# Four steps of weight quantization in each attention block, in place of two

## The diff under test

The number of quantization steps that each attention block runs goes from 2 to 4. Items, their order, the two places for pieces and the queues stay as they are. The 257 items are through after 65 blocks that have such steps, where it took 130.

```diff
                     if wo_steps:
                         wo_steps.pop(0)()
                 else:
-                    quant_step(2)
+                    quant_step(4)
                 if ln3_q:
                     ln3_q.pop(0)()
```

## What the kernel has to compute

```python
x = x + _layernorm(attn(_layernorm(x)))         # x: (2, 8192, 1024), 16 heads of 64, causal
x = x + _layernorm(ffn(_layernorm(x)))

def _quantize(W):
    gamma = jnp.mean(jnp.abs(W))                # over the whole matrix
    return jnp.clip(jnp.round(W / (gamma + EPS)), -1.0, 1.0)
Wq1 = _quantize(W1)                             # W1: (4096, 1024)
Wq2 = _quantize(W2)                             # W2: (1024, 4096)
h = jax.nn.relu(jnp.einsum('bsd,fd->bsf', x, Wq1) + b1)
out = jnp.einsum('bsf,df->bsd', h, Wq2) + b2
```

## Baseline

| what | value |
|---|---|
| measured time, median of 2 runs | 3514.91 us (3512.29 to 3517.53) |
| time of the profiled execution | 3502.7 us |
| its span, slowest core (core 5) | 3501.1 us |
| spans of the 8 cores | 3489.6 to 3501.1 us |
| TensorE matmuls busy | 2433.8 us, 70% |
| ScalarE busy | 1462.0 us, 42% |
| VectorE busy | 763.6 us, 22% |
| GpSimd busy | 587.7 us, 17% |
| mean granted TensorE clock | 0.82 of full speed |
| absolute sums on VectorE, first and last start | 1240.2 and 1984.4 us |
| quantizing passes on VectorE, first and last start | 1997.4 and 2700.0 us |

### One profiled run, no edit

How to read it: one execution, slowest core, us unless ns; L and a number is a source line. 1 busy time by engine, 2 the same in 40 slices (tenths; PEclk the granted TensorE clock), 3 DMA queues, 4 the chain that set the end, 5 groups by cost and what they waited for, 6 DMA issues and landing times.

```text
span 3501.1 us, 39959 instructions; the slowest of 8 cores (3489.6 to 3501.1 us)
## 1 busy us (share of the span) xinstructions
PE 2433.8 (70%) x10122; PEld 852.8 (24%) x10122; DVE 763.6 (22%) x1294; ACT 1462.0 (42%) x2417; POOL 587.7 (17%) x1508
## 2 busy tenths in 40 slices
PE   0348566666587567777777767677777786988984
PEld 0113122222232122222222212222222222433432
DVE  0430112211200013111321222332222003142141
ACT  2122222122223555666576766477667772000000
POOL 0100111111112232111211132322222002010011
PEclk9879787888798657777787777788888888999997
DMA  6454443443332223333243344354444223545434
GB/s 188 118 153 98 152 119 118 131 127 119 122 99 84 76 78 84 98 99 98 73 116 104 101 122 113 86 141 130 123 131 119 57 59 91 150 130 142 144 118 159
DMA packets 436559, 399.98 MB, mean 114 GB/s; under 512 B 308849, under 2 KB 308849, under 8 KB 436338
## 3 DMA queue, kind: packets, MB, share of 16 engines
q1 hardware_dynamic: 373362, 252.42, 27.9%
q10 hardware_dynamic: 36864, 67.13, 6.3%
q0 software_dynamic: 26112, 77.89, 6.2%
HBM read 281.70 MB, written 84.15 MB: 104 GB/s over the span
## 4 chain that ended last, share of the span: by engine, by line
PE 45%; DMA 16%; ACT 13%; issue 10%; DVE 7%; POOL 5%; SPq 3%; ACTq 1%; POOLq 0%; DVEq 0%
PE oa_ps L708 13%; DMA kfm<-kevac_sb 6%; PE oa_ps L857 6%; PE oa_ps L595 5%; PE sc_ps L672 5%; ACT expT_sb L692 4%; PE sc_ps L878 3%; DMA wq<-qp_sb 3%; DMA xb_sb<-x_batch 3%; PE op_ps L672 2%; POOL expT_sb L697 2%; PE op_ps L750 2%; ACT kevac_sb L692 2%; DMA qscr_sb<-wqT 2%; SPq L357 2%
## 5 line engine op out<-in xcount | busy, mean ns | idle before, releaser
L692 ACT ACTIVATE expT_sb<-sc_ps 128x1024 bf16<-128x1024 f32 x581 | 576.9, 1036 | 194.6 <-PE sc_ps L672 104.0
L708 PE MATMUL oa_ps<-expT_sb,vband_sb 128*65 128x512 bf16 (+13 forms) x1710 | 526.3, 398 | 145.0 <-POOL expT_sb L697 103.1
L672 PE MATMUL sc_ps<-qu_sb,kband_sb 64*128 64x512 bf16 (+13 forms) x1710 | 337.2, 409 | 126.9 <-ACT expT_sb L692 90.6
L577 PE MATMUL sc_ps<-fm_sb,wA_sb 128*128 128x512 bf16 x1024 | 263.4, 418 | 157.6 <-ACT kevac_sb L582 157.6
L692 ACT ACTIVATE kevac_sb<-op_ps 128x1024 bf16<-128x1024 f32 x283 | 293.4, 1037 | 117.3 <-PE op_ps L672 47.2
L595 PE MATMUL oa_ps<-wB_sb,fm_sb 128*128 128x512 bf16 x1024 | 254.7, 412 | 97.6 <-ACT vstage_sb L601 81.7
L708 PE MATMUL oa_ps<-kevac_sb,vband_sb 128*65 128x512 bf16 (+13 forms) x850 | 261.4, 395 | 67.2 <-POOL kevac_sb L697 51.2
L672 PE MATMUL op_ps<-qu_sb,kband_sb 64*128 64x512 bf16 (+13 forms) x850 | 177.9, 410 | 97.5 <-ACT kevac_sb L692 47.9
L686 ACT ACTIVATE expT_sb<-sc_ps 128x224 bf16<-128x224 f32 (+12 forms) x548 | 190.7, 357 | 125.7 <-POOL expT_sb L697 24.8
L708 PEld LDWEIGHTS oa_ps<-expT_sb,vband_sb 128*65 128x65 bf16 x1710 | 136.9, 121 | 384.3 <-issue 373.4
L697 POOL TENSOR_TENSOR expT_sb<-expT_sb,dmask_sb 128x32 bf16<-128x32 bf16 x676 | 169.5, 252 | 327.8 <-ACT expT_sb L692 198.1
(11 more groups left out here) (97 smaller groups left out, 2537.7 us busy)
## 6 DMA issues: line engine op xcount, KB each, us to landing
vband_sb<-vtm SPq DMA_DIRECT2D x160, 260.0 KB, 3.8
kband_sb<-kfm SPq DMA_DIRECT2D x160, 256.0 KB, 2.9
xb_sb<-x_batch SPq DMA_DIRECT2D x64, 512.0 KB, 4.8
qscr_sb<-w1T ACTq DMA_DIRECT2D x128, 256.0 KB, 3.7
qscr_sb<-w2T ACTq DMA_DIRECT2D x128, 256.0 KB, 3.8
vtm<-vstage_sb POOLq DMA_DIRECT2D x64, 260.0 KB, 2.4
ln1b<-lno_sb POOLq DMA_DIRECT2D x64, 256.0 KB, 2.4
kfm<-kevac_sb POOLq DMA_DIRECT2D x128, 128.0 KB, 2.0
```

The lines of the kernel that those rows point to most:

```text
L577: O("tensor", lambda e, kc=kc, dc=dc, fs=fs, pa=pa: e.matmul(pa, wA_sb[:, dc * 1024 + kc * 128: dc * 1024 + (kc + 1) * 128], fm_sb[:, (fs ...
L672: sl=sl, qoff=qoff, pp=pp: e.matmul(pp[:, h2 * 512 + qoff:(h2 + 1) * 512], kband_sb[64 * h2: 64 * h2 + 64, sl * 1024 + (kb % 8) * 128: sl ...
L692: O("scalar", lambda e, pp=pp, ee=ee: e.activation(ee, pp, AF.Exp, scale=0.125), reads=pbufs, writes=ebufs)
L708: sp=(kb == nkb - 1): e.matmul(oa_ps[0:65, h2 * 512 + qoff:(h2 + 1) * 512], vband_sb[:, sl * 1040 + (kb % 8) * 130 + h2 * 65: sl * 1040 + ...
```

## Expected

In attention TensorE and ScalarE pace each other, with nothing to hide a ScalarE stall. Summing +100, quantizing +131 and freed blocks -26 make +205 us; less some 50 us from the clock, about 3670 us, range 3590 to 3760.

## Timing with the edit

New time over old: 1.0956, so slower.

The changed kernel takes 3858.40 us (median of 11 runs) against 3519.48 us (median of 10), a ratio of 1.0956 with a 95% interval of 1.0933 to 1.0979: slower by 9.6%, or about 340 us. These medians are over all timings, while all ratios here leave out the timings in which one die ran at a lower clock than the other, which leaves the run with all three removals a single timing and no interval.

What follows compares the result with a forecast made beforehand.

Steps and rivals of the forecast that it cites:

- nothing hides a ScalarE stall: In attention TensorE and ScalarE pace each other, waiting 0.86 and 1.19 us, so a ScalarE stall would lengthen the block.
- the third load waits for a piece of its own burst: On ScalarE's queue, third and fourth loads wait for computes of pieces that the first two loads have only just requested.
- the 3.6 us from a load's issue to VectorE: Time a loaded piece was read to take from issue to VectorE, used for the growth of a block.
- 3.1 us for a summing block: Summing phase: two sums of 0.69 us follow a piece's arrival, delaying ScalarE's exponential; 32 blocks grow by 100 us.
- 4.1 us for a quantizing block: Quantizing phase: five passes of about 0.48 us follow a piece's arrival; 32 blocks grow by 131 us.
- the serial stores may add to it: Quantizing phase: serial stores might lengthen a block beyond 4.1 us; no size was given.
- 50 us back from the clock: With TensorE waiting more, its granted clock may rise and pay back some 50 us, an estimate.
- 26 us back from freed blocks: 32 blocks freed of quantizing go from 10.5 to 9.7 us each; freed summing blocks give back little.

Runs made afterwards that it cites:

- the run with all three removals: Changed kernel plus four places for loaded pieces, stores free of one another and loads on SyncE: 3619.02 us profiled, some 2.8% slower than the kernel before.

## Looking back

### Why the prediction was right in direction and wrong in size

The forecast was 3670 us, 155 us more than before; the measured time is 3858 us, 188 us above the forecast. A step here loads a piece of the weights, sums or quantizes it on VectorE and, where it quantizes, stores it; a burst is the steps that run at one block's end.

**Main cause.** The change doubles the steps of a burst from two to four but leaves two places for loaded pieces, two places for quantized ones, and stores that wait for one another. The third and fourth step of a burst can then start only when the first two are through (loaded, computed and, where they quantize, stored), and in-order queues pass that wait on to attention: ScalarE's exponentials stand behind the load instructions (131 us in 20 summing blocks and 157 us in 18 quantizing ones, where it was 22 and 20 us in 24 blocks each before), and the causal masks that GpSimd applies in the last two blocks of a head pair stand behind the stores. With four places of each kind, stores free of one another and the loads on SyncE, four steps a block took 0.988 of the kernel before (0.981 to 0.995), and the growth of 4.7 us a summing block and 7.8 us a quantizing block fell to 0 and 1.0. The rate of work is not the cause; the number of places is, with the chained stores and the queues that hold the waits. Which of these edits could be left out was not tested beyond the runs told below, nor was the old rate of two steps with the same edits.

**Right: nothing hides a ScalarE stall, and the third load waits for a piece of its own burst.** In the trace after, four loads held ScalarE's queue for 5.66 us at a summing block's end, and TensorE stood 4.57 us where 0.86 was usual. One reading in it was off without effect: the 3.6 us from a load's issue to VectorE ran from the second load of a pair to the pass over the first load's piece, which was itself issued at 2563.66 and took 4.0 us; the sum started from the same second load, so its end stands. Four places for loaded pieces alone brought summing from 15.5 to 12.0 us a block.

**Mis-sized: 3.1 us for a summing block.** This was the forecast growth; it was 4.7 us. The estimate took the plain case, where the first two pieces are summed in advance; in such a block ScalarE's wait grew from 1.19 to 4.86 us. After a head pair's end VectorE is first held by the epilogue (the normalization of the pair's output), so that ScalarE waits for all four sums, up to 10.4 us. Four places for loaded pieces left 1.2 us of the growth, and moving the loads off ScalarE's queue as well took it away.

**The step that failed most: 4.1 us for a quantizing block, with "the serial stores may add to it" priced at nothing.** It was 7.8 us, and the 3.7 us on top are 120 us of the time in 32 blocks. After a block with masks ScalarE stood 9.97 us, because VectorE waited for a place that a late store had to empty. Of the 7.8 us, freeing the stores of one another alone gave back 1.5 us, four load places alone 0.6, both together 2.8: the limits lie over each other, and taking one away mostly uncovers the next. With the loads on SyncE as well a block still took 15.0 us, and only four places to store from, added to these, brought 11.6. The profile before had the warning: VectorE (line 490, the first quantizing pass) waited 154.6 us, in 52 waits, for stores to land, already at two pieces a block:

```profile
  DVE qp_sb L490: 154.6, 52
```

**Wrong sign: 50 us back from the clock.** The idea was that a TensorE that stands more gets a higher clock; the 50 us were not worked out from any row. The granted clock fell, from 0.74 to 0.66 in query tile T=1 and from 0.79 to 0.72 in T=2, and the matmuls took 27 us more in total. After the stalls looked at TensorE ran at the lower of its two levels (1.2 GHz): a pair of value matmuls took 1.06 us, and 0.62 some groups later. The 27 us are small beside the 350 us by which the span grew. With part of each stall filled by repeated matmuls the slow pairs came later and the ratio was the same (1.0957), so that run did not separate the clock's cost; what it is beyond the 27 us of busy time stays open.

**Too low: 26 us back from freed blocks.** It was about 77 us, since both kinds of freed block gave back some 1.2 us, the summing ones too, which the forecast had put at almost nothing.

Together the terms missed by 50 us (summing), 119 us (quantizing), -51 us (freed blocks) and 50 us (clock), 168 of the 188 us.

### What to carry to other kernels

Before raising the number of background steps per burst, compare it with the number of places that each step takes: once a burst is longer than the places, its latency, here 3.2 us in the median for a load of the changed kernel and 2.6 us for a store, is paid inside the burst and on whichever engine issues the transfer. Work out the growth for every link of the chain (place to load into, place to store from, stores chained by one name in the tracker, the queue's owner), since removing one link of several shows little. Put waiting transfers on a queue with no work on the critical path behind them; with four load places and free stores that took a further 1.0 us off a summing block and 0.6 us off a quantizing one, while alone it left most of the loss.

### What the runs showed of the hardware

TensorE stood still more and was granted less clock: 0.66 of full speed in a query tile where its matmuls were busy for 52% of the time, 0.88 where they were busy for 78%. Within one block of the changed kernel, the windows are the first 2.9 us after a stall, a stretch later in the block, and the stall itself (length, busy by engine, granted clock, DMA share, GB/s):

```profile
2338.10:2341.00 2.90, 2.90 (x8) 0.51 (x7) 0.92 (x3) 2.64 (x3) 0.58 (x1) 0.50 0.32 80
2341.70:2345.50 3.80, 3.47 (x16) 0.98 (x14) 1.31 (x3) 3.39 (x4) 0.58 (x1) 1.00 0.37 114
2332.50:2338.00 5.50, 0.00 (x0) 0.01 (x1) 2.53 (x6) 1.14 (x2) 0.54 (x1) 0.68 0.82 231
```

Over the 5.5 us of standing still the granted clock was 0.68 in the mean, so it fell within them; the first 2.9 us of work ran at 0.50 (1.2 GHz), and from 2341.70 on it was 1.00 again (2.4 GHz). In the run that repeated matmuls in the stall, the 3.2 us of repeats ran at 1.00, and so did the first group after the 2.49 us of idling that followed; the next 2.9 us ran at 0.50:

```profile
2338.40:2339.20 0.80, 0.80 (x4) 0.23 (x4) 0.00 (x0) 0.80 (x2) 0.00 (x0) 1.00 0.81 220
2339.40:2342.30 2.90, 2.90 (x8) 0.48 (x6) 1.45 (x4) 2.62 (x3) 0.58 (x1) 0.50 0.18 59
```

So in this run the clock fell while TensorE was already at work again. The mean clock of that run was 0.82 against 0.79, without any gain in time.
